# Convolution and routed low-rank layer: rows grouped by channel group, array columns as position blocks, the convolution's result turned by VectorE

**Trace summary.** One profiled execution on the slowest core, in us unless ns is written; L12 is line 12 of the kernel. 1 busy time (PEld: TensorE's weight loads), 2 busy tenths in 40 slices (PEclk: granted clock), 3 DMA queues, 4 the chain that ended last, 5 costly groups with the idle time before them and its releaser, 6 DMA issues.

```text
span 121.2 us, 3352 instructions
## 1 busy us (share of the span) xinstructions
PE 107.0 (88%) x1346; PEld 83.8 (69%) x1346; DVE 79.4 (65%) x242; ACT 49.8 (41%) x140; POOL 25.1 (21%) x29
## 2 busy tenths in 40 slices
PE   0049994859999999999999999999999999999990
PEld 0038892647886778778877887788768786888860
DVE  1090069997799378938894879487957792645641
ACT  0403580673553345434543554254426451645000
POOL 6900402363130402140214012401340030000000
PEclk9999999999999999999999999999999999999999
DMA  3999993000020202020202020202020202021122
GB/s 109 318 393 314 390 387 119 5 0 5 0 89 11 80 3 87 0 92 0 87 5 87 0 87 8 87 0 92 0 92 0 87 0 92 0 87 48 39 92 87
DMA packets 5823, 10.53 MB, mean 87 GB/s; under 512 B 904, under 2 KB 920, under 8 KB 5808
## 3 DMA queue, kind: packets, MB, share of 16 engines
q1 hardware_dynamic: 5184, 9.44, 21.4%
q0 software_dynamic: 288, 0.59, 1.7%
q10 hardware_dynamic: 336, 0.30, 0.8%
HBM read 6.13 MB, written 4.19 MB: 85 GB/s over the span
## 4 chain that ended last, share of the span: by engine, by line
PE 83%; DVE 5%; DMA 4%; ACT 4%; ACTq 1%; issue 1%
PE conv_ps L205 15%; PE low_ps L222 13%; PE y_ps L246 12%; PE y_ps L237 12%; PE y_ps L240 12%; PE trans_ps L215 6%; DMA a_nat<-in_L_ffn_A_dram 4%; PE y_ps L254 3%; PE y_ps L251 3%; PE y_ps L252 3%; DVE x_turn L383 2%; PE y_ps L187 2%; ACTq L309 1%; PE low_ps L228 1%; DVE win L388 1%; DVE w_lo L436 1%
## 5 line engine op out<-in xcount | busy, mean ns | idle before, releaser
L176 POOL TENSOR_TENSOR x_sb<-x_sb,b_bc 128x512 f32<-128x512 f32 x16 | 20.4, 1277 | 71.8 <-DVE x_turn L383 65.3
L317 ACT ACTIVATE conv_sb<-conv_ps,ctx_T 128x128 f32<-128x128 f32 x64 | 18.3, 372 | 21.1 <-PE conv_ps L205 21.1
L237 PE MATMUL y_ps<-w_hi,c_hi 128*128 128x512 f32 x64 | 26.6, 415 | 0.0
L240 PE MATMUL y_ps<-w_lo,c_hi 128*128 128x512 f32 x64 | 25.3, 395 | 0.0
L205 PE MATMUL conv_ps<-win,conv_lhs 32*32 32x256 f32 (+1 forms) x864 | 18.6, 376 | 2.7 <-DVE win L388 2.7
L222 PEld LDWEIGHTS low_ps<-ag_T,c_T 128*128 128x128 f32 x128 | 15.9, 190 | 4.8 <-issue 4.8
L246 PE MATMUL y_ps<-w_hi,c_lo 128*128 128x512 f32 x64 | 18.9, 417 | 0.0
L222 PE MATMUL low_ps<-ag_T,c_T 128*128 128x136 f32 x128 | 18.7, 289 | 0.0
L383 DVE STREAM_TRANSPOSE x_turn<-x_sb 128x512 f32<-128x512 f32 x16 | 17.7, 1103 | 0.0
L205 PEld LDWEIGHTS conv_ps<-win,conv_lhs 32*32 32x32 f32 x864 | 11.8, 106 | 8.3 <-DVE win L388 3.4
L240 PEld LDWEIGHTS y_ps<-w_lo,c_hi 128*128 128x128 f32 x64 | 12.1, 188 | 2.3
(11 more groups left out here) (70 smaller groups left out, 105.5 us busy)
## 6 DMA issues: line engine op xcount, KB each, us to landing
x_sb<-in_x_dram SPq DMA_DIRECT2D x16, 256.0 KB, 8.0
out_dram<-out_sb SPq DMA_DIRECT2D x16, 256.0 KB, 2.0
w_nat<-in_L_ffn_W_base_dram SPq DMA_DIRECT2D x4, 256.0 KB, 4.0
a_nat<-in_L_ffn_A_dram ACTq DMA_DIRECT2D x1, 256.0 KB, 5.0
b_nat<-in_L_ffn_B_dram POOLq DMA_DIRECT2D x1, 256.0 KB, 6.9
b_bc<-in_L_ffn_b_base_dram POOLq DMA_DIRECT2D x1, 256.0 KB, 7.1
taps_nat<-in_L_cond_weight_dram ACTq DMA_DIRECT2D x4, 9.0 KB, 3.3
cond_nat<-in_cond_dram POOLq DMA_DIRECT2D x1, 32.0 KB, 3.9
```

Source lines behind the costliest of these rows:

```text
L176: pool.tensor_tensor(x_sb[:, k, :], x_sb[:, k, :], b_bc[:, :], ALU.add).then_inc(biased, 1)
L237: pe.matmul(y[:, :], hi[:, ph, :], w_hi[:, ph, :], start=(ph == 0), stop=False)
L240: pe.matmul(y[:, :], hi[:, ph, :], w_lo[:, ph, :], start=False, stop=False)
L317: last = act.activation(conv_sb[k % 2][:, t, :], conv_ps[:, t, place * Q:(place + 1) * Q], ACT.Identity, bias=ctx_T[:, T * k + t:T * k + t ...
```

**Timings so far.**

| what | value |
|---|---|
| time, median of 3 | 123.87 us |
| profiled execution: time, span | 123.01 us, 121.2 us |
| PE (TensorE matmul) busy | 107.0 us, 88% |
| DVE (VectorE) busy | 79.4 us, 65% |
| ACT (ScalarE) busy | 49.8 us, 41% |
| POOL (GpSimd) busy | 25.1 us, 21% |
| chain of waits that ended last | PE 83%, DVE 5%, DMA 4%, ACT 4% |
| DVE `turn` (L383), one | 1103 ns |
| DVE `window` (L388), one | 701 ns |
| DVE `c_lo` (L426), one | 681 ns |

**Reference program.**

```python
c = conv1d(x, conv_w, pad=4, groups=4) + (cond @ ctx_w.T)[:, :, None] + bias[None, :, None]
base = c @ W_base.T + b_base                     # 512 x 512
p = softmax(c @ W_gate.T)                        # 8 experts
route = the two largest of p, divided by their sum, the others 0
h = (c @ A.T) * route                            # 8 experts of rank 16
out = x + base + h @ B.T
```

**Patch.** The four samples of a tile are loaded so that the 32 rows of one channel group over all samples stand together on 32 partitions; each tile is loaded and stored by four transfers in place of one. The array's column blocks, which were the channel groups, are now the blocks of 32 position quarters. So the convolution's result has the positions on the partitions in blocks: one add on VectorE (context, from PSUM) and one 32x32 block transpose on VectorE (`keep_c`) give `c_T`, in place of ScalarE's four activations, TensorE's `transpose_c` and ScalarE's copy. `c_hi` comes from `c_T` on ScalarE, `c_lo` from `c_T` and `c_hi` on GpSimd. The convolution runs for 1, 3, 4, 4 and 4 tiles; its PSUM banks hold four tiles, all of which `keep_c` has to read before the next convolution may start, and so `keep_c` runs two tiles in one round of the VectorE loop (k % 4 == 1). The exponentials go to PSUM. The preparation of weights, context and taps is reordered, and 12 matmuls of zeros run ahead of it. Both versions add x to y on VectorE.

```diff
-    batches = [(0, 1), (1, 1)] + [(k, 2) for k in range(2, TILES, 2)]
-    batch_of = {k: (n, k - first) for n, (first, many) in enumerate(batches) for k in range(first, first + many)}
...
-    x_rows = x.rearrange("n c l -> (n c) l").rearrange("(k p) l -> k p l", p=P)
-    out_rows = out.rearrange("n c l -> (n c) l").rearrange("(k p) l -> k p l", p=P)
+    batches = [(0, 1), (1, 3)] + [(k, 4) for k in range(4, TILES, 4)]
+    batch_of = {k: n for n, (first, many) in enumerate(batches) for k in range(first, first + many)}
+
+
+    x_rows = x.rearrange("(k t) (g i) l -> k g t i l", t=T, g=G)
+    out_rows = out.rearrange("(k t) (g i) l -> k g t i l", t=T, g=G)
...
             def load_x(k):
-                sp.dma_start(x_sb[:, k, :], x_rows[k]).then_inc(x_loaded[k], 16)
+                for g in range(G):
+                    sp.dma_start(x_sb[g * 32:(g + 1) * 32, k, :], x_rows[k, g]).then_inc(x_loaded[k], 16)
 
             def store(k):
                 sp.wait_ge(out_ready, k + 1)
-                sp.dma_start(out_rows[k], out_sb[k % OUTS][:, :]).then_inc(stored[k % OUTS], 16)
-
+                for g in range(G):
+                    sp.dma_start(out_rows[k, g], out_sb[k % OUTS][g * 32:(g + 1) * 32, :]).then_inc(stored[k % OUTS], 16)
+
+
+            taps = conv_w.rearrange("(a o) i k -> a o (i k)", a=1).to_broadcast([P // CH, CH, CG * TAPS])
+            sp.dma_start(taps_nat[:, :, :], taps).then_inc(taps_loaded, 16)
             load_x(0)
...
+            def keep_c_lo(k):
+                pool.wait_ge(c_hi_ready, k + 1)
+                wait(pool, low_done, k)
+                pool.tensor_tensor(c_lo[k % 2][:, :, :], c_T[k % CS][:, :, :], c_hi[k % 2][:, :, :].bitcast(F32),
+                                   ALU.subtract).then_inc(c_lo_ready, 1)
+
+            def add_bias(k):
+                pool.wait_ge(turned, k + 1)
+                pool.tensor_tensor(x_sb[:, k, :], x_sb[:, k, :], b_bc[:, :], ALU.add).then_inc(biased, 1)
...
             pool.wait_ge(bb_loaded, 16)
-            for k in range(TILES):
-                pool.wait_ge(turned, k + 1)
-                pool.tensor_tensor(x_sb[:, k, :], x_sb[:, k, :], b_bc[:, :], ALU.add).then_inc(biased, 1)
+            add_bias(0)
+            add_bias(1)
+            keep_c_lo(1)
+            for k in range(1, TILES):
+                if k + 1 < TILES:
+                    add_bias(k + 1)
+                    keep_c_lo(k + 1)
 
         @block.tensor
...
             def convolve(n):
                 first, many = batches[n]
+                place = first % 4
                 pe.wait_ge(windowed, first + many)
                 wait(pe, conv_kept, first)
                 for a in range(BLK):
-                    for g in range(G):
-                        for t in range(T):
-                            rows = slice(t * ROWS, (t + 1) * ROWS)
-                            last = pe.matmul(conv_ps[g * 32:(g + 1) * 32, t, 0:many * Q],
+                    for qb in range(QB):
+                        for g in range(G):
+                            rows = slice(g * ROWS, (g + 1) * ROWS)
+                            last = pe.matmul(conv_ps[qb * 32:(qb + 1) * 32, g, place * Q:(place + many) * Q],
                                              conv_lhs[rows, a, g, :, :],
-                                             win[rows, first:first + many, g, a:a + Q],
+                                             win[rows, first:first + many, :, qb * 32 + a:qb * 32 + a + 32],
                                              start=(a == 0), stop=(a == BLK - 1))
                 last.then_inc(conv_done, 1)
 
-            def transpose_c(k):
-                pe.wait_ge(conv_kept, k + 1)
-                wait(pe, c_lo_ready, k)
-                for s in range(T):
-                    last = pe.transpose(trans_ps[:, s * P:(s + 1) * P], conv_sb[k % 2][:, s, :], ident[:, :])
-                last.then_inc(trans_done, 1)
-
             def low_rank(k):
                 pe.wait_ge(c_T_ready, k + 1)
-                wait(pe, hw_lo_ready, k)
+                wait(pe, hw_ready, k)
                 for ph in range(PH):
-                    last = pe.matmul(low_ps[:, 0:ER + E], c_T[k % 2][:, ph, :], ag_T[:, ph, :],
+                    last = pe.matmul(low_ps[:, 0:ER + E], c_T[k % CS][:, ph, :], ag_T[:, ph, :],
...
             def transpose_hw(k):
                 pe.wait_ge(hw_ready, k + 1)
-                pe.transpose(low_ps[:, HW_T], hw[k % 2][:, :], ident[:, :]).then_inc(hw_trans_done, 1)
+                wait(pe, hw_lo_ready, k)
+                pe.transpose(hw_ps[:, HW_T], hw[k % 2][:, :], ident[:, :]).then_inc(hw_trans_done, 1)
 
...
+            pe.wait_ge(w_lo_ready, 3)
             low_rank(0)
-            pe.wait_ge(prep_lo, 1)
+            transpose_b()
             base_hi(0)
+            base_lo(0)
             convolve(1)
-            base_lo(0)
             transpose_hw(0)
-            transpose_b()
-            transpose_c(1)
-            convolve(2)
 
             for k in range(1, TILES):
                 low_rank(k)
                 if k == 1:
-                    pe.wait_ge(prep_lo, 5)
+                    pe.wait_ge(b_hi_ready, 1)
+                    pe.wait_ge(b_lo_ready, 1)
+                base_hi(k)
                 experts(k - 1)
+                if k + 1 == TILES:
+                    transpose_hw(k)
+                base_lo(k)
                 if k + 1 < TILES:
-                    transpose_c(k + 1)
-                base_hi(k)
-                transpose_hw(k)
-                base_lo(k)
-                if k % 2 == 0 and k + 2 < TILES:
-                    convolve(batch_of[k + 2][0])
+                    transpose_hw(k)
+                if k % 4 == 2 and k + 2 < TILES:
+                    convolve(batch_of[k + 2])
             experts(TILES - 1)
...
-            def keep_conv(k):
-                n, place = batch_of[k]
-                act.wait_ge(conv_done, n + 1)
-                wait(act, trans_done, k - 1)
-                for t in range(T):
-                    last = act.activation(conv_sb[k % 2][:, t, :], conv_ps[:, t, place * Q:(place + 1) * Q], ACT.Identity,
-                                          bias=ctx_T[:, T * k + t:T * k + t + 1])
-                last.then_inc(conv_kept, 1)
-
-            def keep_c(k):
-                act.wait_ge(trans_done, k + 1)
-                wait(act, low_done, k - 1)
-                src = trans_ps[:, :].rearrange("q (tg ph o) -> q ph tg o", ph=PH, o=CG)
-                act.copy(c_T[k % 2][:, :, :].rearrange("q ph (tg o) -> q ph tg o", o=CG), src).then_inc(c_T_ready, 1)
-                act.copy(c_hi[k % 2][:, :, :].rearrange("q ph (tg o) -> q ph tg o", o=CG), src).then_inc(c_hi_ready, 1)
+            act.dma_start(cond_nat[:, :], cond).then_inc(cc_loaded, 16)
+            act.dma_start(ctxw_nat[:, :], ctx_w).then_inc(cc_loaded, 16)
+            act.dma_start(bias_col[:, :], bias.rearrange("(c a) -> c a", a=1)).then_inc(bias_loaded, 16)
+            act.dma_start(gate_nat[:, :], w_gate).then_inc(gate_loaded, 16)
+            for half in range(2):
+                pair = slice(half * OB // 2, (half + 1) * OB // 2)
+                act.dma_start(w_nat[:, pair, :], w_rows[:, pair, :]).then_inc(w_loaded[half], 16)
+
+            def keep_c_hi(k):
+                act.wait_ge(c_T_ready, k + 1)
+                wait(act, low_done, k)
+                act.copy(c_hi[k % 2][:, :, :], c_T[k % CS][:, :, :]).then_inc(c_hi_ready, 1)
...
             def exponentials(k):
                 act.wait_ge(route_step, ROUTE_STEPS * k + 2)
-                act.activation(expo[:, :], logits[:, 0:E], ACT.Exp, bias=neg_max[:, :]).then_inc(exp_done, 1)
+                act.activation(low_ps[:, EXPO], logits[:, 0:E], ACT.Exp, bias=neg_max[:, :]).then_inc(exp_done, 1)
...
             def window(k):
                 dve.wait_ge(turned, k + 1)
                 dve.transpose(win[:, k, :, 1:1 + Q],
-                              x_turn[k % 2][:, :, :].rearrange("p s (g c) -> p g s c", g=G)).then_inc(windowed, 1)
+                              x_turn[k % 2][:, :, :].rearrange("p s (t i) -> p t s i", t=T)).then_inc(windowed, 1)
+
+            def keep_c(k):
+                dve.wait_ge(conv_done, batch_of[k] + 1)
+                wait(dve, c_T_ready, k - 1)
+                add = ctx_bank[:, :, k * T:(k + 1) * T].unsqueeze(3).to_broadcast([P, G, T, 32])
+                place = slice((k % 4) * Q, (k % 4 + 1) * Q)
+                dve.tensor_tensor(conv_sb[k % 2][:, :, :].rearrange("p g (t q) -> p g t q", q=32),
+                                  conv_ps[:, :, place].rearrange("p g (t q) -> p g t q", q=32), add,
+                                  ALU.add).then_inc(conv_kept, 1)
+                dve.wait_ge(conv_kept, k + 1)
+                wait(dve, low_done, k - CS + 1)
+                wait(dve, c_lo_ready, k - CS + 1)
+                dve.transpose(c_T[k % CS][:, :, :].rearrange("q ph (s o) -> q s ph o", o=CG),
...
```

(164 more changed lines are left out.)

106 lines of the change are left out of this document (40 added, 66 removed).

**Predicted.** TensorE bounded the loop before; after, VectorE's work plus its wait for each four-tile convolution. From tile 1's `low_rank`, 17 + 2 x 24.6 + 4 x 4.7 + 10 gave 95 us, a span of 124; predicted 126 us, range 119 to 131.

**Effect.** The edit cost 9.1% of the run time.

The changed kernel took 134.7 us (median of 4 runs, 134.45 to 135.23) against 123.7 us for the kernel before, a ratio of 1.0915 with a 95% interval of 1.0849 to 1.098: 9% slower. The profiled execution has a span of 132.1 us where it was 121.2, 10.9 us more. From the page of the kernel after: the span, the busy time, the strip by fortieths of the span (3.3 us each), and the engines' shares of the chain of waits.

A forecast was written before the change was run, and what follows sets the result against it.

The forecast's parts named there:

- TensorE bounds the loop before, and VectorE the loop after: Steady loop: TensorE busy all 30.00 us from 50 to 80 before; after, VectorE 5.2 to 5.6 us a tile, TensorE about 5.3.
- the four-tile convolution takes 3.4 us and idles VectorE for some 3.0: Loop, once in four tiles: convolution 3.4 us in place of 4.26; VectorE's next `keep_c` waits for it, idle some 3.0 us.
- four tiles then cost as much as before: Loop: four tiles cost 4 x 5.4 + 3.0 = 24.6 us, 6.15 a tile, the same as before.
- 95 us follow the first low-rank product of tile 1: From `low_rank` of tile 1 on: 17 us, 2 x 24.6, 4 x 4.7 and 10 sum to 95 us.
- the start is no shorter, with tile 1's first low-rank product near 29 us: Preparation: VectorE gets copies and `keep_c` between the weight remainders, so `low_rank` of tile 1 starts near 29 us.
- the last store adds 1 us: End of the kernel: the last store is four issues at about 0.52 us each, 1 us later.
- the time could end at 116 us if the convolution were hidden: Loop, other side: convolution hidden or much under 3.4 us, tiles at TensorE's 5.3 us, end about 116; chance of faster 0.27.

**Why the prediction was right about the loop and wrong about the two ends.**

The main cause: the change made the kernel 11 us slower (134.7 against 123.7 us) outside the loop that it rebuilt. It moved the loads of the low-rank weights A and the dense weights W behind the first rows of x, or beside them on another queue, while TensorE's queue now begins with A and W. A was transposed at 13.5 us in place of 7.7, the first convolution started at 20.0 us in place of 11.1, and 4.9 us came back when A and W alone were issued first (129.8 us). The rest lies at both ends: after the last add the stores took 5.9 us in place of 2.5, 3.4 more, and with A and W first the first low-rank product of tile 1 still started at 31.9 us in place of 28.7, 3.2 later. There the first convolution waited 2.60 us for x of tile 0, which now landed last.

**That TensorE bounds the loop before, and VectorE the loop after: right, by a narrow margin.** In four tiles of 24.2 us the chain of waits goes along VectorE for 16.9. The prediction gave VectorE 5.2 to 5.6 us a tile; a round in which the timeline shows no wait took 5.14 us, of which VectorE was busy for some 4.9. TensorE, put at 5.3 us a tile, was busy for 5.6.

**That the four-tile convolution takes 3.4 us and idles VectorE for some 3.0: right.** It took 3.45 us and VectorE waited 3.46 us for it, once in four tiles. By this sum, and by no run that hid the convolution, that is where a gain of the loop went: TensorE was rid of a transpose and of some of the convolution, and each time the batch of four has to be finished before VectorE can go on.

**That four tiles then cost as much as before: right.** They were to cost 24.6 us and took 24.2, against 4 x 6.14 = 24.6 before. From the first low-rank product of tile 1 to the last add the two kernels took 89.5 and 90.0 us.

**That 95 us follow the first low-rank product of tile 1: right as a sum.** It was 132.1 - 36.7 = 95.4 us, in part by luck: the eight tiles took 48.4 us in place of 49.2, the next four 18.1 in place of 18.8, and the last 11.8 in place of 10, and these misses cancel. The predicted 126 us fell short of 134.7 nearly all by what lies ahead of that product.

**That the start is no shorter, with tile 1's first low-rank product near 29 us: wrong, and this is the step that failed.** It was 36.7 us, 8 us later than the 28.7 before. The prediction counted VectorE's work in the preparation and gave the loads no term. It did not follow which transfer TensorE's queue waits for first, nor that A now stands behind four transfers of x on the same queue and W beside them on another. With each load of x taking 32 whole rows of one sample, in place of 8 rows of each of four, x landed at 6.9 us in place of 12.2, and the kernel still took 134.1 us, as A and W were late all the same (that kernel gives the convolution other rows than it needs, and so only measures). With A and W first and x still landing at 11.9 us it took 129.8. So it is the order that set the start, and the landing of x counts only once A and W come early.

The second part of the 9 us before the first convolution is TensorE's own order. From A to the first convolution it was 11.06 - 7.72 = 3.3 us before and 20.02 - 13.48 = 6.5 after, since half of W's transposes and the context's products now stand between; the clock is no part of it, as A's transposes took 1.10 and 1.13 us, both as at the lower level. No run undid that alone.

**That the last store adds 1 us: the mechanism right, the size wrong.** The prediction took four issues at 0.52 us for one tile, a price read from loads of whole tiles. It added 3.4 us: the last two adds come close together, so eight issues stand in a row, and in the grouped form each takes 0.65 us, 5.22 us in all. With the stores alone in whole rows of one sample, eight issues took 3.61 us, the end 3.7 us in place of 5.9, and the kernel 132.8 us.

**That the time could end at 116 us if the convolution were hidden: not seen.** It was not hidden in any batch of four.

How the price splits between A and W was not taken apart by a run of its own. With A and W first and whole rows in loads and stores the kernel took 126.4 us, 2.3 more than the one before; by its trace the first convolution waits 1.80 us there for x of tile 0, but no run took that wait away.

**What to carry to other kernels.**

When a change touches loads, write down for the start of each engine's queue which transfer it waits for, and issue those transfers first: here an order of loads was worth 4.9 us, while making another transfer land 5 us earlier, ahead of the ones waited for, was worth 0.6. Read the start and the end of the timeline apart from the loop: the loop's sum came out within half a microsecond in four tiles, and the 11 us lay beside it. A tile cut into four transfers costs four issues, and at the end of this kernel nothing was left to hide them.

**What the hardware showed that was not expected.**

The order in which a transfer runs through its rows set how many DMA engines worked on it. Four samples by 8 rows gave 100 GB/s with the engines busy for 0.26 of their time, and 8 rows by four samples gave 200 GB/s at 0.53, with the same rows of 2 KB in both, while transfers were queued up. The Trainium skill, page "DMA: Bandwidth & Descriptors", section "Why a DMA increments its semaphore by 16 and not by 1", says that a transfer is spread over the largest number of engines up to 16 that divides the slowest dimension of both its sides. This case's trace agrees: 16 x 0.26 = 4.2 and 16 x 0.53 = 8.5 engines' worth of work. As an estimate, the issues alone, 0.62 us for each 64 KB, would let the 4 by 8 loads reach about 106 GB/s, so their 100 by itself does not tell the two limits apart; the 8 by 4 loads, slower to issue, moved twice as much out of what was queued, and that does.

The issue of a transfer of 64 KB on SyncE's queue took 0.42 us in whole rows, 0.62 us as 4 by 8 and 0.67 us as 8 by 4 (medians of 64 loads each), so issuing allows the 8 by 4 loads about 98 GB/s, and 94 were moved later on.

W, issued from ScalarE's queue from 3.5 us on, took 10.0 us from issue to landing (median of its two halves), beside x from SyncE's queue. The Trainium skill says on the same page, section "Issuing engines are not separate DMA queues", that transfers started by ScalarE, SyncE or GpSimd run on the same 16 DMA engines and interleave. The trace agrees: sent ahead of x on one queue, W's halves took 5.5 us, and W was being transposed at 7.7 us.

The 12 matmuls of zeros ahead of the preparation ran from 1.05 to 5.35 us. In the kernel after, TensorE then stood still until 13.5 us but for two small transposes, the granted clock fell to 0.50 (1.2 GHz), and the four transposes of A took 1.13 us. With A first they came 0.3 us after the zeros, at a granted clock of 1.00 (2.4 GHz), and took 0.75 us; there too the granted clock then fell, after TensorE had been busy for 1.55 of the 2 us from 8 to 10, and stood at 0.50 from 10 to 22 us. In the kernel before, the column shows 1.00 at that place, but the four took 1.10 us, as at the lower level.

In the loop the granted clock of the kernel after fell once more, to 0.50 from 46 to 48 us, after TensorE had been busy for only 1.48 of the four us before 46. It cost little: from the first low-rank product of tile 1 to the next convolution it was 50.3 - 36.7 = 13.6 us, and 50.0 - 36.8 = 13.2 with the loads in whole rows, where the clock stayed at 1.00 from 34 to 54 us.
